# Attention and mixture-of-experts block: expert weight splits moved a head earlier, masks of the last head on GpSimd, one block normalised by two engines, unread products on zeros

### What is the reference?

```python
q, k = rmsnorm(x @ wq.T, q_gamma), rmsnorm(x @ wk.T, k_gamma)   # by head; k and v repeated 4 times
v = x @ wv.T
attn = 50.0 * tanh((q @ k.T) * HD ** -0.5 / 50.0)
attn = softmax(where(causal, -inf, attn))
x = layernorm(x + (attn @ v) @ wo.T)                             # x1 in the kernel

shared = sum(relu(x @ sw1[e] + sb1[e]) @ sw2[e] + sb2[e] for e in range(2)) / 2
probs = softmax(x @ router_w + router_b)
topk_p, topk_i = top_k(probs, 6)
gates = scatter(topk_p / sum(topk_p), topk_i)
routed = sum(gates[:, e] * (relu(x @ rw1[e] + rb1[e]) @ rw2[e] + rb2[e]) for e in range(32))
x = layernorm(x + shared + routed)
```

### Which lines change?

Six parts. The high and low parts of the mixed weights (router and rest of the shared experts) and of the shared experts' first weights are made in the last head but one, and those of the second weights in the first step of the last head, instead of steps 0, 1 and 2 of the last head. GpSimd's low parts are interleaved with its masks instead of coming after them. The last head's masks are done by GpSimd as all others are, and the causal tile, VectorE's mask function and its semaphore go. Of the four tiles of x1's first block, ScalarE normalises two (0 and 1) and VectorE two (2 and 3), where ScalarE did all four; in the second block and in the last layer norm the split stays as it was. VectorE clears 128 columns as its first instruction, and TensorE's unread products run on these zeros, nine instead of seven, with no wait for the identity until they are issued. The output's stores are written by other names for the same tiles.

```diff
 ROUNDS = (LAST - FIRST) // 2
-NORM_ACT = (6, 6)
+NORM_ACT = ((0, 1, 4, 5), (0, 1, 2, 3, 4, 5))
+NORM_DVE = tuple(tuple(i for i in range(NT) if i not in tiles) for tiles in NORM_ACT)
 assert FIRST % 2 == 0 and (LAST - FIRST) % 2 == 0
...
         gammas = sb("gammas", [P, 2])
-        causal = sb("causal", [P, 2, P])
         q_square = sb("q_square", [P, T])
...
         wq_in, wo_in = signal("wq_in", unit=16), signal("wo_in", unit=16)
-        consts, mask_made = signal("consts"), signal("mask_made")
+        consts, zeroed = signal("consts"), signal("zeroed")
...
-        masked, last_masked = signal("masked"), signal("last_masked")
+        masked = signal("masked")
         added = signal("added")
...
             sp.dma_start(out[:, 0:HALF, :], result[:, 0:HALF, :]).then_inc(stored.sem, 16)
-            sp.wait_ge(normed[1][1].sem, normed[1][1].value(0, NT - NORM_ACT[1] - 1))
-            sp.dma_start(out[:, NORM_ACT[1]:, :], result[:, NORM_ACT[1]:, :]).then_inc(stored.sem, 16)
+            sp.wait_ge(normed[1][1].sem, normed[1][1].value(0, len(NORM_DVE[1]) - 1))
+            sp.dma_start(out[:, NORM_DVE[1][0]:, :], result[:, NORM_DVE[1][0]:, :]).then_inc(stored.sem, 16)
...
             nc.gpsimd.memset(ident[:], 0.0).then_inc(consts.sem, 1)
-            nc.gpsimd.memset(causal[:], 0.0).then_inc(consts.sem, 1)
-            pool.wait_ge(consts.sem, consts.at(2))
+            pool.wait_ge(consts.sem, consts.at(1))
             nc.gpsimd.affine_select(out=ident[:], in_=ident[:], compare_op=ALU.not_equal, fill=1.0, base=0,
                                     pattern=[[-1, P]], channel_multiplier=1).then_inc(consts.sem, 1)
-            nc.gpsimd.affine_select(out=causal[:], in_=causal[:], compare_op=ALU.is_ge, fill=MASKED, base=0,
-                                    pattern=[[0, 2], [1, P]], channel_multiplier=-1).then_inc(mask_made.sem, 1)
             def inverse_root(t):
...
+            def mixed_lo_part():
+                pool.wait_ge(mixed_hi_done.sem, mixed_hi_done.at(0))
+                nc.gpsimd.tensor_tensor(mixed_lo, mixed_raw, f32(mixed_hi), ALU.subtract).then_inc(mixed_split.sem, 1)
+            def w1_lo_part(step):
+                pool.wait_ge(w1_hi_done.sem, w1_hi_done.value(0, step))
+                nc.gpsimd.tensor_tensor(w1_lo[:, step], w1_raw[:, step], f32(w1_hi[:, step]),
+                                        ALU.subtract).then_inc(w1_split.sem, 1)
+            def w2_lo_part(step):
+                pool.wait_ge(w2_hi_done.sem, w2_hi_done.value(0, step))
+                nc.gpsimd.tensor_tensor(w2_lo[:, step], w2_raw[:, step], f32(w2_hi[:, step]),
+                                        ALU.subtract).then_inc(w2_split.sem, 1)
             for t in range(len(FRONT) - 1):
...
             inverse_root(len(FRONT) - 1)
-            for n in range(STEPS - NSTEP):
+            for n in range(STEPS):
                 h, i = divmod(n, NSTEP)
-                if n + 2 < STEPS - NSTEP and masks_of(n + 2):
+                if n + 2 < STEPS and masks_of(n + 2):
                     mask(n + 2)
+                if h == H - 2 and i == 3:
+                    mixed_lo_part()
+                if h == H - 2 and i == 4:
+                    for step in range(NWHOLE):
+                        w1_lo_part(step)
+                if h == H - 1 and i == 0:
+                    for step in range(NWHOLE):
+                        w2_lo_part(step)
                 if i == 2 and h + 2 < H:
...
-            pool.wait_ge(mixed_hi_done.sem, mixed_hi_done.at(0))
-            nc.gpsimd.tensor_tensor(mixed_lo, mixed_raw, f32(mixed_hi), ALU.subtract).then_inc(mixed_split.sem, 1)
-            for step in range(NWHOLE):
-                pool.wait_ge(w1_hi_done.sem, w1_hi_done.value(0, step))
-                nc.gpsimd.tensor_tensor(w1_lo[:, step], w1_raw[:, step], f32(w1_hi[:, step]),
-                                        ALU.subtract).then_inc(w1_split.sem, 1)
-            for step in range(NWHOLE):
-                pool.wait_ge(w2_hi_done.sem, w2_hi_done.value(0, step))
-                nc.gpsimd.tensor_tensor(w2_lo[:, step], w2_raw[:, step], f32(w2_hi[:, step]),
-                                        ALU.subtract).then_inc(w2_split.sem, 1)
...
                 act.wait_ge(tanh_done.sem, tanh_done.at(n))
-                if masks_of(n) and n < STEPS - NSTEP:
+                if masks_of(n):
                     act.wait_ge(masked.sem, masked.at(mask_event(n)))
-                elif masks_of(n):
-                    act.wait_ge(last_masked.sem, last_masked.at(mask_event(n) - mask_event(STEPS - NSTEP)))
                 if n < 2:
...
                     q_hi(h + 1, 1)
-                if h == H - 1 and i == 0:
+                if h == H - 2 and i == 3:
                     mixed_hi_part()
-                if h == H - 1 and i == 1:
+                if h == H - 2 and i == 4:
                     for step in range(NWHOLE):
                         w1_hi_part(step)
-                if h == H - 1 and i == 2:
+                if h == H - 1 and i == 0:
                     for step in range(NWHOLE):
...
             def normalise(k, b, to):
-                tiles = range(b * HALF, min((b + 1) * HALF, NORM_ACT[k]))
+                tiles = [i for i in NORM_ACT[k] if i // HALF == b]
                 act.wait_ge(norm_shift_done.sem, norm_shift_done.value(k, b))
...
                 normalise(1, b, result)
-            act.wait_ge(normed[1][0].sem, normed[1][0].value(0, NORM_ACT[1] - 1))
-            tiles = slice(HALF, NORM_ACT[1])
+            act.wait_ge(normed[1][0].sem, normed[1][0].value(0, len(NORM_ACT[1]) - 1))
+            tiles = slice(HALF, NORM_DVE[1][0])
             act.dma_start(dram["out"].rearrange("(i p) d -> p i d", p=P)[:, tiles, :],
...
                 lo(wo_lo[:], wo_raw[:], wo_hi[:]).then_inc(wo_split.sem, 1)
-            def mask(n):
-                dve.wait_ge(tanh_done.sem, tanh_done.at(n))
-                for first, blocks, stride in masks_of(n):
-                    part = capped[:, n % 3, first:first + blocks * stride].rearrange(
-                        "p (b c) -> p b c", b=blocks)[:, :, 0:P]
-                    last = nc.vector.tensor_tensor(part, part, causal[:, 0:blocks, :], ALU.add)
-                last.then_inc(last_masked.sem, 1)
...
+            nc.vector.memset(q_square[:, 0:P], 0.0).then_inc(zeroed.sem, 1)
             for b in range(NB):
...
                 if i == 3:
-                    if h == H - 2:
-                        dve.wait_ge(mask_made.sem, mask_made.at(0))
-                        mask(n + 2)
                     if h >= 1:
...
                 if i == 4:
-                    if h == H - 2:
-                        mask(n + 2)
                     sum_keys(h, 0)
...
             add(n)
-            mask(n + 3)
             residual(H - 2, 0, 0)
             add(n + 1)
-            mask(n + 4)
             residual(H - 2, 0, 1)
...
-            def normalise(k, to):
-                dve.wait_ge(norm_rstd.sem, norm_rstd.value(k, 1))
-                for i in range(NORM_ACT[k], NT):
+            def normalise(k, b, to):
+                dve.wait_ge(norm_rstd.sem, norm_rstd.value(k, b))
+                for i in NORM_DVE[k]:
+                    if i // HALF != b:
+                        continue
                     nc.vector.tensor_scalar(to[:, i, :], norm_in[k][:, i, :], mean_var[:, k, i, 0:1],
...
             residual(H - 2, 1, 0)
+            normalise(0, 0, x1)
             add(STEPS - 2)
...
             whole_lo(0, 0)
-            normalise(0, x1)
+            normalise(0, 1, x1)
             whole_lo(1, 0)
...
                 statistics(1, b)
-            normalise(1, result)
+            normalise(1, 1, result)
...
         def _(pe):
-            pe.wait_ge(consts.sem, consts.at(3))
-            for _ in range(7):
-                nc.tensor.matmul(psum[:, 7, 0:P], ident[:], ident[:], start=True, stop=True)
+            pe.wait_ge(zeroed.sem, zeroed.at(0))
+            for _ in range(9):
+                nc.tensor.matmul(psum[:, 7, 0:P], q_square[:, 0:P], q_square[:, 0:P], start=True, stop=True)
+            pe.wait_ge(consts.sem, consts.at(2))
...
                     for i in range(b * HALF, (b + 1) * HALF):
-                        if i < NORM_ACT[0]:
-                            pe.wait_ge(normed[0][0].sem, normed[0][0].value(0, i))
+                        if i in NORM_ACT[0]:
+                            pe.wait_ge(normed[0][0].sem, normed[0][0].value(0, NORM_ACT[0].index(i)))
                         else:
-                            pe.wait_ge(normed[0][1].sem, normed[0][1].value(0, i - NORM_ACT[0]))
+                            pe.wait_ge(normed[0][1].sem, normed[0][1].value(0, NORM_DVE[0].index(i)))
...
                                               x1[:, i, d * P:(d + 1) * P], ident[:], start=i == b * HALF, stop=False,
```

### Where does the old version spend its time?

One profiled execution on the slowest core, in us unless ns is written; L12 is line 12 of the kernel. 1 busy time (PEld: TensorE's weight loads), 2 busy tenths in 40 slices (PEclk: granted clock), 3 DMA queues, 4 the chain that ended last, 5 costly groups with the idle time before them and its releaser, 6 DMA issues.

```text
span 649.7 us, 10204 instructions
## 1 busy us (share of the span) xinstructions
PE 634.4 (98%) x3228; PEld 530.3 (82%) x3228; DVE 511.0 (79%) x986; ACT 429.2 (66%) x526; POOL 91.9 (14%) x118
## 2 busy tenths in 40 slices
PE   8999999999999999999999999999999999999994
PEld 5887888888888888888888667888888888888883
DVE  3558999989999899998999986666666666666675
ACT  6599999899888998989977464333333333333333
POOL 1224212222222212222021310000000000000001
PEclk9999999999999999999999999999999999999998
DMA  7032121101211021110020100111111111111101
GB/s 258 1 98 66 66 66 35 33 6 62 66 34 33 2 66 34 34 34 1 34 84 1 33 10 25 55 48 48 42 47 46 43 48 48 48 48 48 48 26 65
DMA packets 25606, 30.72 MB, mean 47 GB/s; under 512 B 7392, under 2 KB 21856, under 8 KB 25568
## 3 DMA queue, kind: packets, MB, share of 16 engines
q1 hardware_dynamic: 25008, 29.86, 15.2%
q10 hardware_dynamic: 560, 0.39, 0.2%
HBM read 29.13 MB, written 1.12 MB: 47 GB/s over the span
## 4 chain that ended last, share of the span: by engine, by line
PE 89%; DVE 5%; ACT 2%; issue 2%; POOL 1%; DVEq 0%; ACTq 0%; POOLq 0%
PE psum_attn L1399 64%; PE psum_attn L1670 20%; PE psum_attn L1445 4%; DVE res L1056 1%; DVE prob_sum L1009 1%; DVE prob_lo L923 1%; DVE stats L1226 1%; POOL rstd L585 1%; PE psum_attn L1395 1%; ACT capped L678 0%; ACT v_all L811 0%; ACT k_norm L811 0%; DVE key_sum L1036 0%; ACT prob L700 0%; PE psum_attn L1463 0%
## 5 line engine op out<-in xcount | busy, mean ns | idle before, releaser
L858 ACT ACTIVATE capped<-psum_attn,b 128x1024 f32<-128x1024 f32 x44 | 49.1, 1117 | 147.2 <-PE psum_attn L1399 147.2
L1264 DVE TENSOR_TENSOR qT_lo<-prob,qT_hi 128x1024 fp32r<-128x1024 f32 x43 | 52.7, 1226 | 75.7 <-ACT qT_hi L867 75.7
L1399 PE MATMUL psum_attn<-x_hi,wq_hi 128*128 128x512 f32 x244 | 96.0, 393 | 0.3 <-ACT capped L847 0.3
L1399 PE MATMUL psum_attn<-x_hi,wq_lo 128*128 128x512 f32 x244 | 95.4, 391 | 0.0
L1399 PE MATMUL psum_attn<-x_lo,wq_hi 128*128 128x512 f32 x244 | 95.4, 391 | 0.0
L700 ACT ACTIVATE prob<-capped 128x1024 f32<-128x1024 f32 (+1 forms) x80 | 77.8, 972 | 10.0 <-DVE prob_sum L1009 2.8
L678 ACT ACTIVATE capped<-psum_attn 128x1024 f32<-128x1024 f32 (+1 forms) x80 | 75.1, 939 | 7.9 <-PE psum_attn L1399 7.1
L1670 PE MATMUL psum_attn<-qT_hi,wq_hi 128*128 128x512 f32 x184 | 72.9, 396 | 0.6 <-DVE qT_lo L923 0.6
L1670 PE MATMUL psum_attn<-qT_lo,wq_hi 128*128 128x512 f32 x184 | 72.7, 395 | 0.0
L1670 PE MATMUL psum_attn<-qT_hi,wq_lo 128*128 128x512 f32 x184 | 72.5, 394 | 0.0
L923 DVE TENSOR_TENSOR prob_lo<-prob,prob_hi 128x1024 fp32r<-128x1024 f32 (+1 forms) x59 | 67.8, 1149 | 4.3 <-ACT prob_hi L710 4.2
(11 more groups left out here) (170 smaller groups left out, 1374.6 us busy)
## 6 DMA issues: line engine op xcount, KB each, us to landing
wq_raw<-in_w SPq DMA_DIRECT2D x92, 128.0 KB, 2.0
rinv_all<-rinv SPq DMA_DIRECT2D x16, 512.0 KB, 4.0
wq_raw<-in_wq SPq DMA_DIRECT2D x4, 512.0 KB, 5.0
wo_raw<-in_wo SPq DMA_DIRECT2D x4, 512.0 KB, 4.4
prob_sum<-in_xT SPq DMA_DIRECT2D x2, 512.0 KB, 4.5
res<-in_x SPq DMA_DIRECT2D x1, 1024.0 KB, 10.0
oT_lo<-rinv SPq DMA_DIRECT2D x2, 512.0 KB, 3.8
capped<-in_wkv SPq DMA_DIRECT2D x1, 512.0 KB, 6.6
```

What stands on the lines that cost most here:

```text
L858: nc.scalar.activation(hidden[:, s, :], slot[s], ACT.Relu, bias=bias).then_inc(relu_done.sem, 1)
L1264: nc.vector.tensor_tensor(h_lo[:, s, :], gated[:, s, :], f32(h_hi[:, s, :]), ALU.subtract).then_inc(h_split.sem, 1)
L1399: mm = nc.tensor.matmul(out, stationary, moving, start=first and j == 0, stop=final and j == len(passes) - 1, skip_group_check=True)
```

### How fast was the old version?

| what | value |
|---|---|
| time, median of 3 runs | 650.81 us (650.78 to 651.34) |
| the profiled execution's own time | 651.51 us |
| span of the profile | 649.7 us |
| TensorE products busy | 634.4 us (98%) |
| VectorE busy | 511.0 us (79%) |
| ScalarE busy | 429.2 us (66%) |
| GpSimd busy | 91.9 us (14%) |
| chain that ended last, share of TensorE | 89% |
| chain that ended last, share of VectorE | 5% |
| mean granted clock of TensorE | 0.997 |

### What was predicted before the run?

The prediction took TensorE as the bound, 634.4 of 649.7 us busy, so only short stalls could be won: 0.35 + 0.3 + 0.8 = 1.45 us less, giving 649.3 us, range 648.2 to 650.6.

### What happened to the run time?

About level: a run takes 0.15% less time than it did.

The changed kernel takes 649.98 us as the median of 19 runs (649.36 to 650.74), against 650.91 us before (650.29 to 651.81, 19 runs): a ratio of 0.9985 with a 95% interval of 0.9979 to 0.9991. By the ratio that is about 0.98 us less, with 0.59 to 1.37 inside the interval. The two profiled executions are further apart than that: spans of 649.7 and 647.7 us, 2.0 us. One pair of traces and the timed runs therefore tell different stories, and most of the experiments serve to say which part of the 2.0 us is in every execution.

What follows compares the result with a forecast made beforehand.

Steps and rivals of the forecast that it cites:

- the start: Kernel start: unread products released near 1.0 us instead of 1.83, quick pace 0.85 us sooner, half won; gain 0.35 us.
- the last head's start: Last head's start: of TensorE's 0.85 us stand for a VectorE residual, 0.3 us goes as the mask ahead leaves.
- x1's first block: First block of x1: two tiles on VectorE close gaps in TensorE's eight transposes; up to 1.0 us, counted 0.8.
- The rival for a slower kernel: Last two heads: GpSimd's masks and subtractions hold VectorE, two more stalls like the 0.85 us one, 652.5 us; slower 0.05.

### Why the forecast of 649.3 us met the time, and where its terms were wrong

**The main cause.** The measured gain of about 0.98 us (ratio 0.9985, interval 0.9979 to 0.9991) is, for 0.85 us, work of the last two attention heads and of x1's first block that no longer makes TensorE wait. Two products serve as marks around that stretch, one in the last head but one and one at the start of the second routed step. Between them the kernels without this part take 62.35, 62.38 and 62.32 us, and those with it 61.50 and 61.52 us, whatever start they have. From the second mark on all eight traces take 252.7 to 252.8 us, the loop of the routed experts 242.07 us before and 242.09 after, so all of it reaches the end. It is the traces that show this: timed with the old start put back, the change came out 0.4 us faster by the ratio, with an interval from 1.0 us faster to 0.2 us slower, which allows 0.85 us and does not show it. What is left for the new start is 0.13 us, with an interval of about -0.26 to 0.52 us, taken by subtraction.

**The sum.** The forecast was 1.45 us less (0.35 for the start, 0.3 for the last head's start, 0.8 for x1's first block), 649.3 us (650.81 less 1.45 is 649.36), in a range of 648.2 to 650.6. The time was 649.98 us, inside the range, but the gain is about two thirds of the sum: 0.15%, within the band of 0.2% to which the forecast gave 0.39, where "faster by over 0.2%" had 0.56. Two terms were wrong in opposite directions, 0.70 us too much and 0.45 us too little, so that the time fell into the range is in part luck.

**x1's first block, forecast 0.8 us, measured 0.10 us.** This step failed. The prediction counted the gaps between eight transposes, 2.0 us for 1.0 us of work. The gaps did go: the transposes take 1.2 us. But the products that need x1 do not wait for the transposes. They wait for x_lo, the low part of the transposed block, which VectorE makes, and VectorE works through its queue without a pause there. The two tiles that it took over (0.72 us) stand ahead of its last additions of the exponentials (the key sums) and of x_lo, and the first product on x1 now waits 0.54 us for x_lo where it had waited for nothing. With all four tiles on ScalarE again that product started 0.27 us earlier, measured from the same mark, and a later wait for a split of the hidden features, 0.64 us where the changed kernel has 0.23, made the changed kernel the faster one, by 0.10 us. That is one trace, and equal code repeats within 0.06 us, so 0.10 us is a small gain at most; 0.8 us is excluded. The forecast had counted 0.65 us of VectorE's time as giving "some back"; it gave nearly all back.

**The last head's start, forecast 0.3 us, measured 0.75 us.** The forecast took TensorE's wait of 0.85 us for a residual of VectorE and counted 0.3 us of it as gone, since the mask ahead of that residual leaves VectorE. The stretch's 0.85 us less the 0.10 us above is 0.75 us, for the masks and the splits together (62.35 us before against 61.60 with both and the block on ScalarE alone). The direction was right and the size was not. Before, VectorE's add of 128 columns took 1.34 us beside a subtraction of GpSimd of 1.28 us, then came a mask of 0.28 us, then the residual for which TensorE stood 0.85 us. The forecast expected the second weights' subtractions, which move to this place, to hold VectorE as long. They do stand beside it, 1.62 us for two, but they are two instructions: the add ends with the first of them (which ends near 354.9 us, the add at 355.05), in 0.72 us, and the residual, which reads one of its two tensors from PSUM, starts beside the second and takes its usual 0.88 us. So what counts is whether VectorE still has an instruction with two inputs in SBUF to do while GpSimd subtracts. With the masks on VectorE again and the splits early, the mask stood beside the second subtraction, took 0.82 us instead of 0.28, and TensorE's wait was 0.76 us. With the splits late again and the masks on GpSimd, the add took 1.34 us and the wait was 0.65 us. Either half alone leaves most of the wait, and is worth about 0.24 us (masks) or 0.18 us (splits) by these stretches; putting one back costs 0.51 us (splits) or 0.57 us (masks), more together than the 0.75 us that both are worth, since either brings back the same wait.

The Trainium skill describes this ("SBUF — State Buffer", section "SBUF: two separate sides"): VectorE and GpSimd share a pair of SBUF ports, and a VectorE operation with two SBUF inputs and a GpSimd operation that reads SBUF exclude each other for a whole instruction. By that rule, the traces agree: 1.34 us beside a subtraction of 1.28 us, 0.72 us and 0.82 us beside halves of one of 1.62 us, and the residual at 0.86 to 0.88 us with or without GpSimd beside it.

**The start, forecast 0.35 us, not settled.** The forecast let the quick pace of the products come 0.85 us sooner and won half of that. The kernel before with the new start alone gave a ratio of 0.9994 (0.9985 to 1.0003), 0.4 us less, which agrees with the forecast and with nothing at all. That unread products bring the quick pace forward is shown: without any the kernel took 2.26 us more in the median (1.0035, 1.0022 to 1.0049), and its useful products ran at half pace until near 9.8 us instead of 7.6. That late pace accounts for 1.06 us in the trace, and how the rest of the 2.26 us comes about is not shown. What the forecast left out is that the moment of the quick pace wanders between executions. The first x_hi product, which stands behind the start's products, and the first mark, up to which only the start differs between these kernels, were seen at these times:

| kernel | TensorE's first product, us | first x_hi product, us | first mark, us |
|---|---|---|---|
| before | 1.83 | 14.06 | 334.64 |
| change with the old start | 1.83 | 13.22 | 334.44 |
| change | 1.06 | 12.87 | 333.44 |
| new start alone | 1.06 | 12.94 | 333.71 |
| change, ScalarE alone on x1's first block | 1.06 | 13.50 | 334.34 |
| change, splits late | 1.06 | 12.95 | 334.06 |
| change, masks on VectorE | 1.06 | 12.66 | 333.55 |
| before, no unread products | 5.03 | 15.12 | 336.73 |

The same start gives times 0.84 us apart, so that a pair of profiles says little of a change of 0.35 us. A second source lies behind it: from the x_hi product to the first mark it is 320.6 us in the profiled pair and 320.8 to 321.6 in the other six traces, where TensorE also waits for prob_lo, 0.20 to 0.44 us near 50 us, and in three of them again, 0.24 to 0.34 us near 74 us. The profiled pair, 1.19 us apart here and 2.0 us in all, shows twice the mean gain. What is still open is the mean that the new start gains; the two intervals together allow anything from a loss of 0.2 us to a gain of about 0.5 us.

**The rival for a slower kernel**, that GpSimd's masks and subtractions side by side would bring two more stalls, 652.5 us, did not happen: no new wait of TensorE on a mask or exponential shows, and the last masks took 0.29 and 0.55 us on GpSimd.

### What carries over to other kernels?

When an engine gets half of another's work to close gaps, ask what the consumer behind the gaps waits for: if that comes from the queue of the engine that got the work, the gap only moves. VectorE instructions with two SBUF inputs and GpSimd's subtractions are to be placed as pairs that exclude each other, so an instruction moved off VectorE and one moved on GpSimd can each be worth little alone and much together. Compare two traces by marks inside them around the edited stretch, not by their spans: here the stretch repeated within 0.06 us in kernels that had the same code there, while the spans wandered by a microsecond.

### What did the runs show of the hardware?

- With the granted clock shown as 1.00 from the start, the first useful products still ran at half pace: weight loads 0.85 us apart until near 9.8 us in the kernel without unread products, 0.43 us after. At a start the spacing of records tells the pace, and the granted clock's column does not.
- The moment of the quick pace moved by up to a microsecond and more between executions of the same start: the first eight useful records took 4.02 us and 4.96 us with the old start, 3.67 to 4.34 us with the new one. The Trainium skill ("TensorE: Matmul & The Clock Gate", section "What you observe") says that this moment differs by 500 ns either way from run to run. These traces show a wider spread, and the measurement decides: with the same old start the spacing of the weight loads halves near 7.6 us in the kernel before and near 5.8 us in the change with the old start. The first load at the quick spacing, before and then with the old start:

```profile
7.69 0.19 PEld L1399 LDWEIGHTS psum_attn<-prob_sum,k_norm 128*128 128x128 f32 x1 [0.45 <-issue]
```

```profile
6.00 0.19 PEld L1400 LDWEIGHTS psum_attn<-prob_sum,k_norm 128*128 128x128 f32 x1 [0.36 <-issue]
```

- In two executions the quick pace came before the inputs had landed (18 unread records in 3.96 and 3.71 us instead of 4.21), and TensorE then stood 0.18 and 0.44 us for a DMA. In those two a still earlier start had nothing more to gain.
